# Decoder layer on one core: a written-out step order, and PSUM banks handed out oldest reader first

## The chip, the core and the metric

The kernel runs on one NeuronCore of a Trainium2 chip. Its engines are TensorE (PE in the profile; its weight loads are shown as PEld), VectorE (DVE), ScalarE (ACT), GpSimd (POOL) and SyncE (SP, which issues DMAs). Each engine takes its instructions strictly in program order and waits on semaphores. The metric is the device time of one execution in microseconds (us). The kernel before takes 331.63 us (median of 2 runs, 331.49 to 331.76).

## What is computed

One pre-norm decoder layer on x of shape (4, 512, 128), 16 heads of 8, with a context of 77 rows per batch:

```python
x = x + self_attention(layernorm(x))          # causal, 16 heads, D = 8, biases on q, k, v, out
x = x + cross_attention(layernorm(x), ctx)    # 77 keys, padding mask, no biases
x = x + moe(layernorm(x))                     # 8 experts 128x128, top 2 of softmax(max(gate, 1e-4))
# moe: w = max(p, 0.1) / (sum of the two chosen); y = sum_e w_e * (x @ W_e + b_e) / 2
```

## The kernel before

All of it runs from on-chip memory. Queries and keys are split into three bfloat16 parts and stacked by DMAs, so that one matmul of 64 rows gives scores of float32 quality. The softmax subtracts an exact row maximum: a first pass of score matmuls (`peak`, in the first half of batch 0 `tile_peak`, for cross-attention `xpeak`) is reduced by VectorE to row maxima, these are split (`split_peaks`), transposed (`turn_peaks`) and written by DMA as extra rows into the query stack. Then `scores` gives the transposed scores, ScalarE takes their exp into `probs` (L884), GpSimd zeroes the causal half (L773) and `values` multiplies by V. `xscores` (exp at L891) and `xvalues` do the same for cross-attention, with a ring of six `xprobs`.

The program is a list of steps (kind, batch, index). Every engine's code walks the same list, `SCHEDULE`, and does its own part of each step, so the list alone fixes the order on TensorE, VectorE, ScalarE, GpSimd and SyncE. Per batch the steps are:
- `ln_stats` (VectorE, then `rstd` on GpSimd, L733), `ln_norm` (VectorE, L961), `turn_x` (TensorE transposes, ScalarE copies): one layer norm; index 0 ahead of self-attention, 1 ahead of cross-attention, 2 ahead of the experts.
- `project_q`, `project_k`, `project_xq` (TensorE; ScalarE casts the high part at L834 or L843, GpSimd subtracts), `split_q`, `split_k`, `split_xq` (ScalarE casts the middle part at L848, GpSimd makes the low one, SyncE issues six DMAs at L652 as the parts come). `project_v`.
- `peak`, `scores`, `values`, `take_mix` (ScalarE), `mix`, `turn_mix`, `add_attention` (the residual sum, L1040).
- `xpeak` x6, `split_xpeaks`, `turn_xpeaks` (two DMAs), `xscores` x8, `xvalues` x4, `xmix` x2, then `turn_mix` and `add_attention` with index 1.
- `gate`, `choose` (a chain of 20 small VectorE operations, one small exp on ScalarE in it), `expert` x8 (TensorE product at L1347, VectorE `yw` product at L1091), `turn_gate`, `expert_bias`, `sum_experts` x4 (GpSimd at L784 and L787; two of batch 3 on VectorE), `store`.

There is one `xq_stack` for all batches: `split_xq` of a batch waits for the last `xvalues` of the batch before.

`plan()` makes the list before the program is built. It simulates the engines with a table of costs (`COSTS`), keeps eight chains of steps with priorities (`ORDER`, `GAIN`), takes the step that could start first or weighs most, and puts in `warm` steps (1 to 8 filler matmuls at L1150, read by nobody) where it expects TensorE idle and its clock in danger. It also hands out the 8 PSUM banks: a step takes a bank that the simulation says is free, with the fewest free neighbours, the one freed last among them. `peak`, `xpeak`, `scores` and `xscores` take two neighbouring banks. TensorE waits ahead of a step until the last reader of the bank is done (`bank_free`).

## Time and profile before

| | |
|---|---|
| median of 2 runs | 331.63 us (331.49 to 331.76) |
| the profiled execution's own time | 330.84 us |
| its span, first to last instruction | 329.0 us |
| mean granted TensorE clock | 0.935 |
| filler matmuls in the program (8 at its start not counted) | 78 |

The profile page gives busy time by engine, a strip of the span in 40 slices, and groups of instructions by source line. Busy time of TensorE counts pipelined matmuls, so merged rows overlap a little. The trace answers further questions: what an engine waited for, who did what in a stretch of time, and busy time by stage. A granted clock of 1.00 is TensorE at 2.4 GHz, 0.5 is 1.2 GHz; values between are means.

### The profile page before, as it was taken

The page shows a single profiled execution, that of the slowest core. Times are in us where ns is not written, and L with a number is a line of the kernel's source. Part 1 is how long each engine was busy: PE and PEld are TensorE (multiplying, and loading weights), DVE is VectorE, ACT ScalarE, POOL GpSimd, SP SyncE. Part 2 cuts the span into 40 slices and gives each one's busy share as a digit, 9 for nine tenths or more (in the row PEclk, how much of TensorE's full clock was granted, in tenths as well). Part 3 has the DMA queues.
Part 4 walks back from the last instruction along what each step waited for, and adds up shares of the span by engine and source line. Part 5 has one row for each costly group of instructions (what it writes and reads, how often), then busy time and mean ns, then how long its engine had stood idle before and what let it go on. Part 6 is the DMA issues. An engine that isn't in the chain of part 4 may idle for free.

```text
span 329.0 us, 6395 instructions
## 1 busy us (share of the span) xinstructions
PE 271.7 (83%) x2445; PEld 127.7 (39%) x2458; DVE 237.8 (72%) x522; ACT 167.7 (51%) x220; POOL 136.8 (42%) x203
## 2 busy tenths in 40 slices
PE   7798798887989888988878997986987767991891
PEld 3495343342543343433534352433424213350540
DVE  6599888976889798858986938396447933553476
ACT  4551575679748568598378778104561045110000
POOL 7194363337635354115131335537214280068033
PEclk9999999999999999999999999799579997597596
DMA  3843440001501251003000020100003001000000
GB/s 87 226 105 105 108 127 22 3 4 48 147 3 49 72 144 31 6 2 96 7 4 2 1 52 0 50 0 20 18 0 99 0 5 34 1 0 21 11 1 32
DMA packets 19918, 14.32 MB, mean 44 GB/s; under 512 B 2704, under 2 KB 19888, under 8 KB 19888
## 3 DMA queue, kind: packets, MB, share of 16 engines
q1 hardware_dynamic: 19584, 13.66, 15.5%
q8 instruction: 19, 0.31, 0.4%
q10 hardware_dynamic: 304, 0.26, 0.3%
q14 instruction: 11, 0.09, 0.1%
HBM read 2.58 MB, written 1.05 MB: 11 GB/s over the span
## 4 chain that ended last, share of the span: by engine, by line
PE 40%; DVE 31%; ACT 10%; POOL 8%; issue 5%; DMA 3%; SPq 1%; ACTq 1%; DVEq 0%; POOLq 0%
PE banks L1297 7%; DVE peaks L986 6%; PE banks L1130 5%; ACT probs L884 5%; DVE xpeaks L1000 5%; POOL yw L784 5%; PE banks L1317 4%; PE banks L1122 4%; DVE peaks L994 4%; PE banks L1347 3%; DVE normed L961 3%; PE banks L1118 3%; PE banks L1279 3%; DVE yw L1091 2%; PE banks L1229 2%
## 5 line engine op out<-in xcount | busy, mean ns | idle before, releaser
L986 DVE TENSOR_REDUCE peaks<-banks 128x2 f32<-128x768 f32 (+3 forms) x77 | 83.1, 1120 | 18.3 <-PE banks L1234 18.0
L884 ACT ACTIVATE probs<-banks 128x1024 f32<-128x1024 f32 x80 | 79.7, 1026 | 27.1 <-PE banks L1279 24.9
L773 POOL TENSOR_SCALAR_AFFINE_SELECT probs<-probs 128x512 f32<-128x512 f32 (+1 forms) x80 | 44.0, 550 | 77.9 <-ACT probs L884 77.8
L784 POOL TENSOR_TENSOR yw<-yw 128x512 f32<-128x512 f32 (+2 forms) x42 | 34.5, 822 | 49.2 <-DVE yw L1091 30.6
L1297 PE MATMUL banks<-probs,v_s 128*18 128x256 f32 (+3 forms) x512 | 43.3, 444 | 0.7 <-POOL probs L773 0.5
L891 ACT ACTIVATE xprobs<-banks 77x1024 f32<-77x1024 f32 x32 | 31.2, 1017 | 16.2 <-PE banks L1307 16.0
L1347 PE MATMUL banks<-expert_w_s,normed_t 128*128 128x512 f32 x64 | 34.5, 656 | 5.2 <-DVE yw L1091 4.1
L1279 PE MATMUL banks<-q_stack,k_stack 64*128 64x512 bf16 (+3 forms) x256 | 30.4, 301 | 7.0 <-ACT probs L884 3.1
L1229 PE MATMUL banks<-causal_slot,pick_slot 64*128 64x128 bf16 (+2 forms) x308 | 25.5, 243 | 6.7 <-ACT probs L884 2.8
L1234 PE MATMUL banks<-k_stack,q_stack 62*128 62x128 bf16 (+3 forms) x224 | 27.6, 296 | 0.0
L1000 DVE TENSOR_REDUCE xpeaks<-banks 128x12 f32<-128x924 f32 (+1 forms) x24 | 22.6, 1004 | 5.1 <-PE banks L1249 5.1
L1091 DVE TENSOR_TENSOR yw<-banks,g_comb 128x512 f32<-128x512 f32 x32 | 21.0, 685 | 7.1 <-PE banks L1347 4.2
L961 DVE TENSOR_SCALAR normed<-state,moments,rstd 128x128 f32<-128x128 f32 x48 | 16.6, 445 | 11.4 <-POOL rstd L733 11.3
L1317 PE MATMUL banks<-xprobs,xv_s 77*18 77x512 f32 x128 | 19.4, 681 | 4.1 <-ACT xprobs L891 3.6
L1150 PE MATMUL banks<-ones_b 128*128 128x512 bf16 x65 | 21.3, 436 | 0.9 <-issue 0.8
L1279 PEld LDWEIGHTS banks<-q_stack,k_stack 64*128 64x128 bf16 x256 | 9.2, 94 | 32.1 <-issue 10.9
L1130 PE MATMUL banks<-ident,normed 128*128 128x128 f32 x48 | 9.2, 322 | 13.2 <-DVE normed L961 13.1
L1229 PEld LDWEIGHTS banks<-causal_slot,pick_slot 64*128 64x128 bf16 x308 | 11.5, 94 | 21.6 <-ACT probs L884 5.9
L1347 PEld LDWEIGHTS banks<-expert_w_s,normed_t 128*128 128x128 f32 x64 | 11.6, 205 | 20.8 <-issue 8.1
L815 ACT COPY normed_t<-banks 128x512 f32<-128x512 f32 x12 | 7.0, 586 | 24.1 <-PE banks L1130 24.0
L1297 PEld LDWEIGHTS banks<-probs,v_s 128*18 128x18 f32 x512 | 11.2, 98 | 18.8 <-issue 13.6
L733 POOL TENSOR_TENSOR rstd<-var,minus_half 128x4 f32<-128x4 f32 x12 | 12.6, 1049 | 10.0 <-DVE var L953 10.0
(161 smaller groups left out, 407.9 us busy)
## 6 DMA issues: line engine op xcount, KB each, us to landing
q_stack<-parts_q SPq DMA_DIRECT2D x24, 128.0 KB, 2.4
k_stack<-parts_k SPq DMA_DIRECT2D x24, 128.0 KB, 2.4
xq_stack<-parts_x SPq DMA_DIRECT2D x24, 128.0 KB, 2.4
state<-in_x SPq DMA_DIRECT2D x4, 256.0 KB, 4.5
out<-state SPq DMA_DIRECT2D x4, 256.0 KB, 2.3
expert_w_s<-in_expert_w SPq DMA_DIRECT2D x1, 512.0 KB, 4.4
xk_stack<-parts_x SPq DMA_DIRECT2D x6, 77.0 KB
q_stack<-peaks_t ACTq DMA_DIRECT2D x16, 8.0 KB
```

The source lines that it names most:

```text
L773: gp.affine_select(out=v, in_=v, compare_op=ALU.is_ge, fill=0.0, base=0, pattern=pattern, channel_multiplier=-1).then_inc(causal_done, 1)
L784: link(gp.tensor_tensor(y[:, 0:n], y[:, 0:n], y[:, n:2 * n], ALU.add))
L884: ac.activation(probs[:, grp % 2, 2 * u:2 * u + 2, :], both_banks(step), ACT.Exp, scale=SCALE).then_inc(taken_of(step), 1)
L891: ac.activation(xprobs[0:S2, n % XPROBS:n % XPROBS + 2, :], both_banks(step)[0:S2], ACT.Exp, scale=SCALE).then_inc(taken_of(step), 1)
L986: ve.tensor_reduce(peaks[:, f, t, heads[0]:heads[0] + n].rearrange("p a s -> p s a"), both_banks(step)[:, :, 0:n * width].rearrange("p s ( ...
L1000: ve.tensor_reduce(xpeaks[:].rearrange("p s t a -> p s (t a)")[:, :, lo:hi], both_banks(step)[:, :, 0:(hi - lo) * S2].rearrange("p s (h k) ...
L1229: te.matmul(diagonal, in_slot(pick_slot, s)[:, 128 * c:128 * c + 128], in_slot(causal_slot, s)[:, c].unsqueeze(1).broadcast_to([SLOT, n, 1 ...
L1234: last = te.matmul(bank_of(step, s)[:, width * i:width * i + width], in_slot(q_stack, s, MAX_ROW)[:, b % 2, 4 * f + p, 128 * t:128 * t + 128],
L1279: last = te.matmul(bank_of(step, s)[:, col:col + n], in_slot(k_stack, s)[:, b % 2, p, 128 * kt:128 * kt + 128], in_slot(q_stack, s)[:, b % ...
L1297: last = te.matmul(bank_of(step)[32 * j:32 * j + 2 * VW, 128 * kt:S], padded(v_s[:, b % 2, kt], 4 * grp + j), probs[:, grp % 2, slot, col: ...
L1317: last = te.matmul(bank_of(step)[32 * j:32 * j + 2 * VW, :], padded(xv_s[0:S2, b], 4 * k + j), xprobs[0:S2, (H * b + 4 * k + j) % XPROBS], ...
L1347: te.matmul(bank_of(step), normed_t[2][:, 128 * t:128 * t + 128], expert_w_s[:, 4 * half:4 * half + 4].rearrange("d e f -> d (e f)"), star ...
```

## The change

The planner is gone. `ORDER` is a string with one letter per step, in the order in which all engines walk them; a digit is a step of that many filler matmuls. `chains()` sorts the steps into eleven chains, one per letter: n (first layer norm, projections, splits), p (peaks), s (scores), a (values, take_mix), m (mix, add_attention, second layer norm, project_xq, split_xq), l (xpeak, turn_xpeaks), y (xscores), c (xvalues, xmix, add_attention, third layer norm, gate, choose), e (expert), u (turn_gate, expert_bias, sum_experts, store), x (context). The steps are the same ones, 505 of them; the fillers go from 78 in 30 places to 62 in 20. A bank is now the one whose last reader stands furthest back in the order. What the engines do in a step is unchanged.

```diff
-COSTS = {
-    "ln_stats": (0, (("dve", 1.45, 0.1), ("pool", 1.0, 0.1))), "ln_norm": (0, (("dve", 1.05, 0.15),)),
...
+ORDER = ("n47n1nnnnnnnnnpppppppppppppppppppnppp11pp1pnn3pppnnppssnpppsspspspnppssaasspnpappappaaaspspspssppaspasapssnppx"
...
+         "lllllulleceuleecuyy3ycccy1yc3yuuycecueyucececuecuceec3e4ccc24u525ueuueueu2e3ueeeeu7uu")
...
+    c = {letter: [] for letter in "npsamlyceux"}
...
+        c["m"] += [("mix", b, 0), ("mix", b, 1), ("turn_mix", b, 0), ("add_attention", b, 0)] + norm(b, 1)
+        c["m"] += [("project_xq", b, 0), ("split_xq", b, 0)]
+        c["l"] += [("xpeak", b, u) for u in range(len(XPEAKS))] + [("split_xpeaks", b, 0), ("turn_xpeaks", b, 0)]
+        c["y"] += [("xscores", b, n) for n in range(PAIRS)]
...
+            c["c"] += [("xvalues", b, g)] + [("xmix", b, g // 2)] * (g % 2)
+        c["c"] += [("turn_mix", b, 1), ("add_attention", b, 1)] + norm(b, 2) + [("gate", b, 0), ("choose", b, 0)]
+        c["e"] += [("expert", b, u) for u in range(2 * T)]
+        c["u"] += [("turn_gate", b, 0), ("expert_bias", b, 0)] + [("sum_experts", b, t) for t in range(T)] + [("store", b, 0)]
...
-                i = min(fit, key=lambda i: (crowd(i), -frees[i])) if fit else min(range(len(frees)), key=lambda i: frees[i])
...
+    def oldest(width):
+
+        return min(range(BANKS + 1 - width), key=lambda i: (max(released[i:i + width]), i))
+
+    for n, letter in enumerate(ORDER):
+        if letter.isdigit():
+            step = "warm", n, int(letter)
+            place[step] = oldest(1)
+            before[step] = (last[place[step]],)
+            steps.append(step)
+            continue
+        step = next(left[letter])
...
+        if has_bank(step):
+            width, pair = 1 + (kind in BOTH), kind in ("values", "xvalues")
+            i = oldest(width)
...
+            for x in range(i, i + width):
+                last[x], released[x] = (i, takes[i]), held if pair else n
...
```

What it moves, at three places. Line numbers of the new kernel are lower by about 258; a row is an instruction, or several alike.

GpSimd, end of its program. `rstd` is that of batch 3's last layer norm; four `yw` and `state` rows are one `sum_experts`. Before, from this `rstd` on:

```order
L733 TENSOR_TENSOR rstd<-var,minus_half 128x4
L784 TENSOR_TENSOR yw<-yw 128x512
L784 TENSOR_TENSOR yw<-yw 128x256
L784 TENSOR_TENSOR yw<-yw 128x128
L787 TENSOR_TENSOR state<-yw,state 128x128
L784 TENSOR_TENSOR yw<-yw 128x512
L784 TENSOR_TENSOR yw<-yw 128x256
L784 TENSOR_TENSOR yw<-yw 128x128
L787 TENSOR_TENSOR state<-yw,state 128x128
L438 UNCONDITIONAL_BRANCH
```

Now, from the same `rstd`, the first twelve rows:

```order
L475 TENSOR_TENSOR rstd<-var,minus_half 128x4
L526 TENSOR_TENSOR yw<-yw 128x512
L526 TENSOR_TENSOR yw<-yw 128x256
L526 TENSOR_TENSOR yw<-yw 128x128
L529 TENSOR_TENSOR state<-yw,state 128x128
L526 TENSOR_TENSOR yw<-yw 128x512
L526 TENSOR_TENSOR yw<-yw 128x256
L526 TENSOR_TENSOR yw<-yw 128x128
L529 TENSOR_TENSOR state<-yw,state 128x128
L526 TENSOR_TENSOR yw<-yw 128x512
L526 TENSOR_TENSOR yw<-yw 128x256
L526 TENSOR_TENSOR yw<-yw 128x128
```

Two sums stood behind this `rstd`, the last two of GpSimd's in batch 3. Now there are four: batch 2's last two have moved from ahead of it to behind it. The `rstd` of batch 2's last layer norm has moved ahead of all four sums of batch 1 in the same way.

ScalarE, where batch 2's cross queries are made. `parts_x<-banks` is the high part, `parts_x<-full_x` the middle one that `split_xq` sends; `probs` are the exps of batch 3's scores. Before:

```order
L834 CAST parts_x<-banks 128x512
L835 COPY full_x<-banks 128x512
L815 COPY normed_t2<-banks 128x512
L906 COPY mixed_t<-banks 128x512
L884 ACTIVATE probs<-banks 128x1024 x3
L909 ACTIVATE g_exp<-g_shifted 128x32
L884 ACTIVATE probs<-banks 128x1024 x7
L912 COPY comb_t<-banks 32x128
L848 CAST parts_x<-full_x 128x512
```

Now:

```order
L576 CAST parts_x<-banks 128x512
L577 COPY full_x<-banks 128x512
L645 COPY mix_t<-banks 128x512
L590 CAST parts_x<-full_x 128x512
L603 COPY peaks_t<-banks 16x512
```

Ten exps and four other instructions between the two casts have gone behind them; the copy of batch 1's last `xvalues` (`mix_t`) is what is left between.

TensorE, where batch 3's `xscores` begin (`xq_stack,xk_stack`). Before, from the first one on (`ones_b` are fillers, `xprobs,xv_s` is `xvalues`, `gate_w_s` is batch 2's gate, `ident,normed` its turn):

```order
L1307 MATMUL banks<-xq_stack,xk_stack 77x512 x6
L1150 MATMUL banks<-ones_b 128x512 x5
L1317 MATMUL banks<-xprobs,xv_s 18x512 x4
L1307 MATMUL banks<-xq_stack,xk_stack 77x512 x4
L1150 MATMUL banks<-ones_b 128x512 x2
L1130 MATMUL banks<-ident,normed 128x128 x4
L1317 MATMUL banks<-xprobs,xv_s 18x512 x4
L1122 MATMUL banks<-gate_w_s,normed_t2 128x8 x4
```

Now:

```order
L872 MATMUL banks<-ident,normed 128x128 x4
L1049 MATMUL banks<-xq_stack,xk_stack 77x512 x4
L892 MATMUL banks<-ones_b 128x512 x3
L1049 MATMUL banks<-xq_stack,xk_stack 77x512 x2
L864 MATMUL banks<-gate_w_s,normed_t2 128x8 x4
L1059 MATMUL banks<-xprobs,xv_s 18x512 x4
```

Batch 2's turn now stands ahead of the first `xscores` and its gate ahead of the first `xvalues`, where it stood behind the second one. `choose`, the experts of batch 2 and its bias follow earlier with it.

## Rows read from the trace of the kernel before

**Rows 1.** The page's busy time by engine, share of the span, instructions.
```profile
PE 271.7 (83%) x2445; PEld 127.7 (39%) x2458; DVE 237.8 (72%) x522; ACT 167.7 (51%) x220; POOL 136.8 (42%) x203
```

**Rows 2.** Busy us (instructions) by stage; then granted clock, DMA share, GB/s.
```profile
0.00:157.00 157.00, 135.86 (x1478) 66.97 (x1488) 128.57 (x242) 104.57 (x135) 72.20 (x115) 1.00 0.27 73
157.00:189.00 32.00, 28.27 (x337) 12.13 (x331) 27.25 (x55) 21.33 (x26) 8.61 (x14) 1.00 0.01 3
189.00:228.00 39.00, 33.34 (x286) 15.84 (x288) 23.34 (x53) 17.05 (x25) 19.66 (x29) 0.96 0.09 23
228.00:246.00 18.00, 15.31 (x74) 6.13 (x70) 9.17 (x43) 10.90 (x15) 4.05 (x5) 0.72 0.05 15
246.00:267.00 21.00, 15.20 (x119) 7.54 (x120) 18.27 (x41) 2.20 (x5) 9.36 (x12) 1.00 0.15 40
267.00:304.00 37.00, 27.41 (x121) 11.07 (x117) 15.64 (x53) 10.55 (x14) 17.11 (x24) 0.81 0.03 10
304.00:329.00 25.00, 16.33 (x46) 7.99 (x46) 15.56 (x41) 1.07 (x3) 5.81 (x8) 0.70 0.06 18
```

**Rows 3.** Waits in total: who waited for whom, us, times, longest us.
```profile
PE banks L1130 <- DVE normed L961: 13.1, 6, 7.8
DVE normed L961 <- POOL rstd L733: 11.3, 4, 4.8
```

**Rows 4.** Timeline 291 to 304 us: start, us, engine, line, operation [idle before it].
```profile
291.22 0.69 DVE L1040 TENSOR_TENSOR state<-banks,state 128x512 f32<-128x512 f32 x1 [0.40 <-PE banks L1122]
...
297.39 0.86 DVE L948 BATCH_NORM_STATS2 stats<-state 128x6 f32<-128x128 f32 x4
...
298.69 0.26 DVE L953 TENSOR_SCALAR var<-moments 128x4 f32<-128x4 f32 x1
...
302.72 1.02 POOL L733 TENSOR_TENSOR rstd<-var,minus_half 128x4 f32<-128x4 f32 x1
...
303.78 1.12 DVE L961 TENSOR_SCALAR normed<-state,moments,rstd 128x128 f32<-128x128 f32 x4 [4.83 <-POOL rstd L733]
```

**Rows 5.** Timeline of TensorE, the ends and starts of the cross rounds.
```profile
187.77 1.04 PE L1317 MATMUL banks<-xprobs,xv_s 77*18 77x512 f32 x8
188.74 0.66 PE L1130 MATMUL banks<-ident,normed 128*128 128x128 f32 x4
...
213.32 0.81 PE L1249 MATMUL banks<-xk_stack,xq_stack 62*128 62x77 bf16 x36
...
227.62 0.84 PE L1307 MATMUL banks<-xq_stack,xk_stack 64*77 64x512 bf16 x6
...
244.67 1.05 PE L1317 MATMUL banks<-xprobs,xv_s 77*18 77x512 f32 x8 [1.23 <-ACT xprobs L891]
...
253.38 0.81 PE L1249 MATMUL banks<-xk_stack,xq_stack 62*128 62x77 bf16 x36
...
266.61 0.84 PE L1307 MATMUL banks<-xq_stack,xk_stack 64*77 64x512 bf16 x6 [1.69 <-DMA xq_stack<-xpeaks_t]
...
281.51 1.91 PE L1317 MATMUL banks<-xprobs,xv_s 77*18 77x512 f32 x8
```

**Rows 6.** Timeline of ScalarE: batch 3's first three cross exps, merged.
```profile
267.09 2.84 ACT L891 ACTIVATE xprobs<-banks 77x1024 f32<-77x1024 f32 x3 [3.42 <-PE banks L1307]
```

**Rows 7.** Timelines of ScalarE and SyncE, batch 2's cross queries.
```profile
192.79 0.59 ACT L834 CAST parts_x<-banks 128x512 bf16<-128x512 f32 x1 [1.40 <-issue]
...
206.79 0.61 ACT L848 CAST parts_x<-full_x 128x512 bf16<-128x512 f32 x1
...
193.45 15.81 SPq L652 DMA_DIRECT2D xq_stack<-parts_x  x6
```

**Rows 8.** The page's group of `values`: count, busy us, mean ns, idle ahead.
```profile
L1297 PE MATMUL banks<-probs,v_s 128*18 128x256 f32 (+3 forms) x512 | 43.3, 444 | 0.7 <-POOL probs L773 0.5
```

**Rows 9.** Groups of TensorE in the first 157 us: idle ahead, and who ended it.
```profile
L1279 PE MATMUL banks<-q_stack,k_stack 64*128 64x512 bf16 (+3 forms) x184 | 22.0, 302 | 4.6 <-DVE peaks L986 2.5 <-ACT probs L884 1.8
L1229 PE MATMUL banks<-causal_slot,pick_slot 64*128 64x128 bf16 (+2 forms) x264 | 21.8, 242 | 6.1 <-ACT probs L884 2.8 <-DVE peaks L986 2.3 <-DMA k_stack<-parts_k 0.8
```

330 lines of the change are left out of this document (37 added, 293 removed).

## The prediction

> **What bounds the kernel now.** I read the page's totals first [rows 1]: TensorE is busy 271.7 of 329.0 us and VectorE 237.8. Neither is full, so order can still pay. Then the busy time stage by stage [rows 2]. I cut the span at events of the cross-attention, since that is a serial chain: `xq_stack` has one copy, so a batch's query parts can be written only when the batch before has used its last `xscores`. The reader should see two regimes. Up to 157 us TensorE is busy 135.9 of 157 and VectorE 128.6, at granted clock 1.00. After 189 us both engines have holes, the clock falls as low as 0.70, and the end is set by a chain from engine to engine. Third came the waits in total [rows 3]: TensorE waited 13.1 us in six places for a layer norm, and VectorE 11.3 us in four for GpSimd's `rstd`. Last, the order of time around those waits [rows 4 to 7].
>
> Batch 3's last layer norm shows it best [rows 4]. The residual sum it needs is written at 291.22 + 0.69 = 291.9 us. Its `rstd` starts at 302.72 and the normalization at 303.78, which is 11.9 us later. Two queues are at fault. VectorE has four `yw` products of batch 2 ahead of the statistics (297.39). GpSimd has batch 2's last expert sums ahead of the `rstd`, though the statistics were ready at 298.69 + 0.26 = 298.95. So 3.8 us is GpSimd's queue and the rest mostly VectorE's.
>
> **The change, part by part.** It adds and removes no work but fillers, 78 against 62. Everything else is position, so I count stage by stage along the cross-attention chain.
>
> Term 1, from batch 3's first `xscores` to its last normalization: before 266.61 [rows 5] to 303.78 [rows 4], 37.2 us. In the new order batch 2's gate and choice stand directly behind the third `xscores`, three experts of batch 2 stand ahead of `add_attention`, and statistics and `rstd` follow it at once, with two `sum_experts` ahead instead of four. Estimate of the parts:
> - First `xscores` to the end of the last `xvalues`, 16.8 us before (281.51 + 1.91 - 266.61 [rows 5]): eight exps at 0.95 (three merged in 2.84 [rows 6]) are 7.6. Around them I put 0.5 until the first starts, 0.8 for a small exp and one 0.59 copy between them, two stops of about 1.05 where the ring of six waits for a product, and the last product at 1.05 [rows 5]. That is 12.1.
> - To the residual sum, 8.5 before (283.4 to 291.9): two copies at 0.59 [rows 7], two transposes at 0.66 and a product at 1.05 [rows 5], the sum 0.69 [rows 4], the mix and one expert product in the way, about 0.8 each, put by the sum and by the product. That is 5.8.
> - To the normalization, 11.9 before: statistics 1.6 (297.39 to 298.95), `rstd` 1.02 [rows 4], 0.2 for the hops. That is 2.8. Queued behind that wait on VectorE is one `yw`, on TensorE the turn and the gate; nothing else waits for them.
>
> Together 20.7 against 37.2, a gain of 16.5. The stretch ran at granted clock 0.81 [rows 2] and part of that will stay, so I take **-14** and keep -9 (VectorE's queue not gone) and -16.5 as bounds. From the normalization on, the orders are alike apart from one expert, 25.2 us to the span's end: **0**.
>
> Term 2, from batch 1's last `xvalues` (187.77) to batch 2's first `xscores` (227.62 [rows 5]), 39.9 us. ScalarE casts the first query parts at 192.79 but the middle part at 206.79, behind ten long exps; SyncE's six DMAs therefore spread over 15.81 us [rows 7], and the first `xpeak` runs at 213.32 [rows 5]. Now the cast stands directly behind the cross copy. From batch 3's round I read what the way then takes: last `xvalues` 244.67 to xpeak 253.38, 8.7 us [rows 5]. So 25.6 becomes about 8.7, 17 less. But it can't all be kept: the work that lay there must run between `xpeak` and `xscores` instead. I counted TensorE's steps there: 10 `scores` at 0.38 (22.0 us for some 57 of them [rows 9]), 8 `values` at 0.87 (43.3 for 48, with overlap taken off [rows 8]), 4 experts put at 1.0 by `xvalues`, 6 `xpeak` at 0.3 (0.81 for three) [rows 5], and 4.5 for four transposes at 0.66 and two products put at 1.0 [rows 5], in sum 21.1. At the 87% busy share of the first 157 us that is 24, where 14.3 were used before. 8.7 + 24 = 32.7 against 39.9: -7. As part of the count hides under a 3 us DMA wait, I take **-8**; bounds 0 (TensorE full there) and -11.
>
> Term 3, batch 2's own `xscores` to its last `xvalues`, 227.62 to 244.67 [rows 5], 17.1 us at granted clock 0.72 [rows 2]. Batch 1's choice no longer lies inside. By the sum of term 1 it could be 12.1; one copy, statistics and a turn stay in: **-3**, bounds 0 and -5. From there to batch 3's first `xscores` (21.9 us) the new order puts `project_xq` behind the last `xvalues`, about +0.8, and takes a `yw` and a bias sum out of VectorE's way, about -1.3: **0**.
>
> Term 4, batch 1's round. Batch 0's gate and choice are moved ahead of batch 1's last `xvalues`, and with what else moved I count 7.5 us more VectorE work before it, 2.8 of ScalarE and 2 of TensorE. VectorE has 32.0 - 27.25 = 4.75 us free in that stage [rows 2]: if it absorbs all it can, 2.8 are left; I take **+4**, bounds 0 and +7.5. What is late by it is the whole chain.
>
> Term 5, the banks and the first 157 us. TensorE idled 4.6 us ahead of `scores` and 6.1 ahead of `peak` there, nearly all for ScalarE or VectorE to empty a bank [rows 9]. By the two orders, `scores` and `peak` steps took 187 banks before, 37 of them with at most two TensorE steps between the bank's last use and this one; now it is 2 of 203, and the commonest distance is four steps where it was three. I take **-3**, bounds 0 and -10; a reader that is itself full gives nothing back. Moving `context_keys` later and `project_v`, `ln_stats` of batch 1 into VectorE's hole before the first peaks cancel to nothing visible: VectorE stays the reader that is waited for.
>
> Fillers: none of them stand any more between batch 0's first turned peaks and batch 3's second `xscores`; 34 did. I cost this at nothing, because denser real work covers it. Without that cover the clock gives way, which is the rival on the other side.
>
> Sum: -14 - 8 - 3 + 4 - 3 = -24. The span goes from 329.0 to 305.0. Its run took 330.84, so 1.84 lies around the span: 306.8. The median of the runs shown is 331.63, 0.8 above that run: **307.6 us**, say 307.5.
>
> **Rivals.**
> - *Only the tail pays.* TensorE is already full in the middle (busy 33.3 of 39 us in 189 to 228 [rows 2]), so shifting work inside it changes nothing: terms 2, 3 and 5 zero, term 4 hidden. 331.6 - 14 = 317.6. For it: the matmul count is the same. Against: 15% idle there and a chain with a 14 us hole. Chance 0.20.
> - *Nearly every bound is met.* -16.5 - 11 - 5 - 6 + 2 = -36.5: 295.1. For it: TensorE's 271.7 us of busy work [rows 1] would still fit. Chance 0.15.
> - *The change does little.* Batch 1's round comes later by its full 7.5, and two expert sums on GpSimd now stand among the causal selects, so `values` wait as long as the `rstd` did here, 3.8 us [rows 4]: 331.6 - 14 + 7.5 + 3.8 = 328.9, within 2%. Chance 0.07.
> - *Slower: the clock gives way.* From 189 to 267 us TensorE was busy 33.3 + 15.3 + 15.2 at granted 0.96, 0.72 and 1.00 [rows 2], which is 58.2 us of work at full clock. With no fillers there, a lower mean clock c makes it 58.2/c. The 24 us gained are gone when 58.2/c = 63.8 + 24, so c = 0.66; at 0.5 it is 116 us, and the kernel takes about 336 + 24 = 360. What speaks against it: 1.00 held to 189 us with only a few fillers, and dips came where TensorE idled again and again (1.23 us ahead of the product at 244.67 [rows 5], 7.8 ahead of a turn [rows 3]). Chance 0.03. The Trainium skill says in "TensorE: Matmul & The Clock Gate", section "What's actually happening", that "the default state is throttled, and activity releases the throttle". By that rule alone fewer fillers speak against this change; the trace agrees so far as the granted clock is 0.70 in the last 25 us, where real work is thin, but there the new order keeps its fillers.
>
> **How the numbers follow.** Likeliest case 0.55, 302 to 313 us; the rivals 0.20, 0.15, 0.07, 0.03. A measurement of this kernel tells about 2% from no change, so faster means under 325.0. The first three cases lie there: 0.90; within 2% 0.07; slower 0.03. The range runs from the edge of the second rival to past the first: 297 to 320.
>
> **What would show it.** In the new trace: batch 1's last `xvalues` near 189 (term 4 and 5 cancel), batch 2's first `xpeak` near 198, its `xscores` near 221, batch 3's first `xscores` near 257, its last normalization near 280, with under 4 us from residual sum to normalization; ScalarE's two casts of batch 2 within 3 us; TensorE's idle time for bank readers down. Wrong would be a granted clock under 0.8 in the middle, a first `xpeak` of batch 2 later than 205, or a normalization again waiting for GpSimd.

## The result, and the profile after

The changed kernel takes **293.65 us** (median of 11 runs, 292.39 to 297.98) beside 331.09 us for the kernel before (10 runs, 326.75 to 333.76): a ratio of 0.8901, 95% interval 0.8858 to 0.8945. Here and below, medians are of all runs, while ratios leave out runs in a slower state, over 1.5% above the fastest of the same kernel, so a ratio can differ a little from the quotient of two medians. The forecast was 307.5 us with a range of 297 to 320. The side was right, the size was not: the change won 37 us where 24 were forecast.

Its page gives a span of 291.9 us. Busy time by engine, against [rows 1]:

```profile
PE 261.9 (90%) x2438; PEld 124.4 (43%) x2442; DVE 236.0 (81%) x522; ACT 166.2 (57%) x220; POOL 135.5 (46%) x203
```

VectorE, ScalarE and GpSimd do the same work as before, to 2 us. Busy time by stage, cut at the events that [rows 2] were cut at (same columns):

```profile
0.00:146.50 146.50, 134.44 (x1473) 65.93 (x1478) 127.95 (x242) 102.76 (x135) 71.54 (x114) 1.00 0.29 78
146.50:179.00 32.50, 31.27 (x351) 13.81 (x343) 29.61 (x76) 23.61 (x31) 9.13 (x15) 1.00 0.01 4
179.00:207.00 28.00, 26.21 (x264) 12.72 (x260) 22.08 (x47) 15.44 (x21) 19.88 (x29) 1.00 0.12 31
207.00:221.00 14.00, 12.84 (x67) 4.78 (x67) 9.29 (x39) 9.40 (x12) 1.57 (x3) 0.76 0.06 19
221.00:242.00 21.00, 16.71 (x120) 8.56 (x116) 15.30 (x33) 3.92 (x7) 11.79 (x15) 0.84 0.16 40
242.00:264.00 22.00, 20.79 (x110) 9.02 (x111) 13.48 (x47) 9.97 (x13) 10.21 (x15) 1.00 0.04 13
264.00:292.00 28.00, 19.60 (x69) 9.57 (x68) 18.29 (x42) 1.07 (x3) 11.40 (x16) 0.85 0.06 20
```

In the first stage TensorE does 134.4 us of work in 146.5, where it did 135.9 in 157: its idle time there fell from 21.1 to 12.1 us. TensorE's timeline at the ends and starts of the cross rounds, against [rows 5]:

```profile
178.06 1.05 PE L1059 MATMUL banks<-xprobs,xv_s 77*18 77x512 f32 x8
...
186.08 0.59 PE L991 MATMUL banks<-xk_stack,xq_stack 62*128 62x77 bf16 x24
...
204.92 0.63 PE L1049 MATMUL banks<-xq_stack,xk_stack 64*77 64x512 bf16 x4
...
220.14 1.05 PE L1059 MATMUL banks<-xprobs,xv_s 77*18 77x512 f32 x8
...
229.94 0.82 PE L991 MATMUL banks<-xk_stack,xq_stack 62*128 62x77 bf16 x36 [1.71 <-DMA xq_stack<-parts_x]
...
241.55 0.63 PE L1049 MATMUL banks<-xq_stack,xk_stack 64*77 64x512 bf16 x4 [0.57 <-DMA xq_stack<-xpeaks_t]
```

With these starts the 37 us can be laid out by the terms of the forecast (us; minus is time won):

| stretch | before | after | change | forecast |
|---|---|---|---|---|
| start to batch 1's last `xvalues` (terms 4 and 5) | 187.77 | 178.06 | -9.7 | +1 |
| to batch 2's first `xscores` (term 2) | 39.9 | 26.9 | -13.0 | -8 |
| to batch 2's last `xvalues` (term 3) | 17.1 | 15.2 | -1.8 | -3 |
| to batch 3's first `xscores` | 21.9 | 21.4 | -0.5 | 0 |
| to batch 3's last normalization (term 1) | 37.2 | 22.3 | -14.9 | -14 |
| to the end of the span | 25.2 | 28.1 | +2.9 | 0 |

The timeline from batch 3's residual sum on, all engines, against [rows 4]:

```profile
260.47 0.69 DVE L782 TENSOR_TENSOR state<-banks,state 128x512 f32<-128x512 f32 x1 [0.21 <-PE banks L864]
...
261.19 0.87 DVE L690 BATCH_NORM_STATS2 stats<-state 128x6 f32<-128x128 f32 x4
...
262.77 1.02 POOL L475 TENSOR_TENSOR rstd<-var,minus_half 128x4 f32<-128x4 f32 x1 [1.00 <-DVE var L695]
...
263.76 2.61 POOL L526 TENSOR_TENSOR yw<-yw 128x512 f32<-128x512 f32 x3
263.83 3.16 DVE L703 TENSOR_SCALAR normed<-state,moments,rstd 128x128 f32<-128x128 f32 x4
...
267.04 1.11 PE L872 MATMUL banks<-ident,normed 128*128 128x128 f32 x4 [2.52 <-DVE normed L703]
```

The 11.9 us from the sum to the normalization are now 2.7. But the four writes that took 1.12 us [rows 4] take 3.16, beside three `yw` sums on GpSimd that did not run there before. That is 2.0 of the 2.9 us lost in the last line of the table. Waits in total, against [rows 3]:

```profile
PE banks L872 <- DVE normed L703: 3.2, 3, 2.5
DVE normed L703 <- POOL rstd L475: 1.1, 1, 1.1
```

VectorE's 11.3 us of waiting for `rstd` are 1.1. ScalarE's and SyncE's timelines for batch 2's cross queries, against [rows 7]: the two casts now start 2.3 us apart instead of 14.0, and the six DMAs go out in 3.76 us instead of 15.81.

```profile
177.45 0.59 ACT L576 CAST parts_x<-banks 128x512 bf16<-128x512 f32 x1
...
179.79 0.62 ACT L590 CAST parts_x<-full_x 128x512 bf16<-128x512 f32 x1
...
179.17 3.76 SPq L394 DMA_DIRECT2D xq_stack<-parts_x  x6
```

And TensorE's groups of `scores` and `peak` in the first 146.5 us, against [rows 9]. Idle time ahead of `peak` fell from 6.1 to 1.9 us; ahead of `scores` it stayed, but 1.6 us of it now wait for a DMA.

```profile
L971 PE MATMUL banks<-causal_slot,pick_slot 64*128 64x128 bf16 (+2 forms) x264 | 21.8, 243 | 1.9 <-DMA k_stack<-parts_k 0.9 <-ACT probs L626 0.5
L1021 PE MATMUL banks<-q_stack,k_stack 64*128 64x512 bf16 (+3 forms) x184 | 20.1, 301 | 4.5 <-DMA q_stack<-peaks_t 1.6 <-ACT probs L626 1.6 <-DVE peaks L728 0.6
```

### The profile page after: what moved, and what is told of

It is laid out like the page before. It is cut to its first block, busy times and chain, and to the rows that moved or that the text cites. A ratio compares the mean times of both kernels' runs of the same rounds, so it can differ in the third digit from the quotient of the medians.

```text
span 291.9 us, 6376 instructions
## 1 busy us (share of the span) xinstructions
PE 261.9 (90%) x2438; PEld 124.4 (43%) x2442; DVE 236.0 (81%) x522; ACT 166.2 (57%) x220; POOL 135.5 (46%) x203
## 4 chain that ended last, share of the span: by engine, by line
PE 51%; DVE 23%; ACT 10%; DMA 5%; issue 5%; SPq 2%; POOL 2%; ACTq 1%; DVEq 0%
PE banks L1039 9%; PE banks L1089 7%; ACT probs L626 5%; PE banks L1059 5%; PE banks L864 5%; DVE peaks L736 4%; PE banks L1021 4%; PE banks L872 4%; PE banks L860 3%; DVE peaks L728 3%; DVE xpeaks L742 3%; DVE normed L703 3%; PE banks L971 3%; PE banks L1049 3%; PE banks L892 2%
## 5 line engine op out<-in xcount | busy, mean ns | idle before, releaser
L626 ACT ACTIVATE probs<-banks 128x1024 f32<-128x1024 f32 x80 | 78.5, 1028 | 19.5 <-PE banks L1021 19.1
L1089 PE MATMUL banks<-expert_w_s,normed_t 128*128 128x512 f32 x64 | 35.3, 655 | 0.7 <-DVE xpeaks L742 0.7
L1021 PE MATMUL banks<-q_stack,k_stack 64*128 64x512 bf16 (+3 forms) x256 | 28.0, 300 | 5.4 <-DMA q_stack<-peaks_t 1.6
L833 DVE TENSOR_TENSOR yw<-banks,g_comb 128x512 f32<-128x512 f32 x32 | 21.6, 687 | 11.0 <-PE banks L1089 10.9
L557 ACT COPY normed_t<-banks 128x512 f32<-128x512 f32 x12 | 7.1, 588 | 26.6 <-PE banks L872 25.2
L1021 PEld LDWEIGHTS banks<-q_stack,k_stack 64*128 64x128 bf16 x256 | 9.3, 94 | 25.4 <-issue 10.7
L1059 PE MATMUL banks<-xprobs,xv_s 77*18 77x512 f32 x128 | 18.6, 654 | 1.3 <-ACT xprobs L633 0.7
L703 DVE TENSOR_SCALAR normed<-state,moments,rstd 128x128 f32<-128x128 f32 x48 | 17.5, 464 | 1.1 <-POOL rstd L475 1.1
L1039 PEld LDWEIGHTS banks<-probs,v_s 128*18 128x18 f32 x512 | 10.7, 97 | 17.2 <-issue 12.4
L892 PE MATMUL banks<-ones_b 128*128 128x512 bf16 x58 | 16.9, 425 | 0.4 <-issue 0.3
L1089 PEld LDWEIGHTS banks<-expert_w_s,normed_t 128*128 128x128 f32 x64 | 11.3, 204 | 8.6 <-issue 6.3
L482 POOL TENSOR_TENSOR full_q<-full_q,parts_q 128x512 f32<-128x512 f32 x4 | 4.6, 1158 | 19.6 <-ACT full_q L586 19.6
```

The costliest lines, as they stand in the source:

```text
L626: ac.activation(probs[:, grp % 2, 2 * u:2 * u + 2, :], both_banks(step), ACT.Exp, scale=SCALE).then_inc(taken_of(step), 1)
L1021: last = te.matmul(bank_of(step, s)[:, col:col + n], in_slot(k_stack, s)[:, b % 2, p, 128 * kt:128 * kt + 128], in_slot(q_stack, s)[:, b % ...
L1039: last = te.matmul(bank_of(step)[32 * j:32 * j + 2 * VW, 128 * kt:S], padded(v_s[:, b % 2, kt], 4 * grp + j), probs[:, grp % 2, slot, col: ...
L1059: last = te.matmul(bank_of(step)[32 * j:32 * j + 2 * VW, :], padded(xv_s[0:S2, b], 4 * k + j), xprobs[0:S2, (H * b + 4 * k + j) % XPROBS], ...
L1089: te.matmul(bank_of(step), normed_t[2][:, 128 * t:128 * t + 128], expert_w_s[:, 4 * half:4 * half + 4].rearrange("d e f -> d (e f)"), star ...
```

## Experiments: the order or the banks

Every order below is made from two lists of steps, `NEW` (the changed kernel's) and `OLD` (the one before, with its fillers), by two helpers: `spliced(first, then, at)` takes `first` up to step `at` and then what is left of `then`; `moved(steps, what, behind)` takes steps out and puts them in behind another. Banks go by the new rule unless it is said otherwise. In seven profiles (the first four here, n_norm1_late, n_split_late and n_norm_alone) the granted clock was 0.50 for a while from about 12 us on, and all that follows is 1.7 to 2.3 us later (the early dip; see the last section). Where starts are compared across kernels this is said.

**b_old_lru: of the change only the bank rule.**

```diff
-    order = renumbered(NEW)
+    order = renumbered(OLD)
```

> The order of before, with its fillers, and of the change only the new rule for banks (the bank whose readers stand furthest back in the order; scores and peak steps take a bank used at most two TensorE steps earlier 33 times in 206 instead of 37 in 187). Open is what made the first xpeak of batch 1 start at 146.2 us instead of 156.7. Theory order: the bank rule alone gives little, that xpeak stays at 155 to 157, 329 to 332 us. Theory banks: most of the 10.5 us come with the rule, xpeak at 147 to 150, 321 to 324 us.

**n_planner_banks: only the order.** The new order walks through the old planner's simulation, which hands out the banks.

```diff
-            i = oldest(width)
+                i = min(fit, key=lambda i: (crowd(i), -frees[i])) if fit else min(range(len(frees)), key=lambda i: frees[i])
```

> The new order, but the banks handed out by the planner's old rule. scores and peak steps take a bank used at most two TensorE steps earlier 20 times in 200 instead of 2 in 203. Theory order: within 2 us of the new kernel, 293 to 296 us, first xpeak of batch 1 at 146 to 148. Theory banks: it gives back most of the first 10.5 us, 301 to 304 us, xpeak at 154 to 157.

Measured: the bank rule alone is **slower**, by 2 to 4%: 339.2 us, ratio 1.0301 (1.0195 to 1.0407). The order alone takes 296.75 us, ratio 0.8976 (0.8875 to 0.9078), an interval that overlaps the changed kernel's: by the time of the whole, the new rule gains nothing that these runs can show. Batch 1's first `xpeak` was reduced at 156.7 us before and 146.2 after; here at 166.7 and 149.6, or about 165 and 147 without the early dip. TensorE's groups of `peak` and `scores` up to there, for b_old_lru (L1051, L1101) and then n_planner_banks (L1255, L1305):

```profile
L1051 PE MATMUL banks<-causal_slot,pick_slot 64*128 64x128 bf16 (+2 forms) x264 | 22.7, 250 | 8.4 <-DVE peaks L808 4.4 <-ACT probs L706 2.6 <-ACT full_k L666 0.7
L1101 PE MATMUL banks<-q_stack,k_stack 64*128 64x512 bf16 (+3 forms) x184 | 22.3, 305 | 4.7 <-DVE peaks L808 3.8 <-ACT probs L706 0.6
```

```profile
L1255 PE MATMUL banks<-causal_slot,pick_slot 64*128 64x128 bf16 (+2 forms) x264 | 21.8, 243 | 3.1 <-DMA k_stack<-parts_k 1.5 <-ACT probs L910 0.9 <-DVE peaks L1012 0.5
L1305 PE MATMUL banks<-q_stack,k_stack 64*128 64x512 bf16 (+3 forms) x184 | 20.1, 301 | 4.0 <-DMA q_stack<-peaks_t 1.5 <-ACT probs L910 1.4 <-ACT full_q L870 0.6
```

Neither theory had a loss from the bank rule. In the old order the two groups idle 13.1 us with it, against 10.7 with the planner's banks [rows 9]; in the new order 6.4 with it and 7.1 with the planner's. So the rule is worth 1 us by that point in the order that was written for it, and costs some 8 in the other. Of these 8, 5.9 come between batch 1's first peak and its first `xpeak` (109.6 us with it, 103.8 before), where the granted clock was 1.00 in both; ahead of that peak this profile also ran at 0.80 from 34 to 51 us, so what is the rule's there is not known. The bank that was taken longest ago in the order is not the one that is empty first in time. That is an argument from these rows; which bank is late was not traced, and the idle time of these two groups accounts for only 2.4 of the 8 us.

**h1_old_then_new and h2_new_then_old: half the order each**, cut at batch 1's first `xpeak`.

```diff
-    order = renumbered(NEW)
+    order = renumbered(spliced(OLD, NEW, ("xpeak", 1, 0)))
```

```diff
-    order = renumbered(NEW)
+    order = renumbered(spliced(NEW, OLD, ("xpeak", 1, 0)))
```

> The order of before up to the first xpeak of batch 1, from there the new order without the steps already done; banks by the new rule. If the gains of the two halves are independent, this keeps the 26.9 us won behind that xpeak and lacks the 10.5 won ahead of it: 303 to 306 us. Rival: the later part's gain rests on what the new early order had left or done, and under 20 us of it are seen: over 311 us.

> The new order up to the first xpeak of batch 1, from there the order of before without the steps already done; banks by the new rule. Independent halves: only the 10.5 us ahead of that xpeak, 319 to 322 us, xpeak at 146. Rival: the early gain is work pushed behind that xpeak, which comes back later: over 325 us.

Measured: 313.22 us, ratio 0.9518 (0.9425 to 0.9612), and 324.17 us, ratio 0.9869 (0.9783 to 0.9956). Both medians are higher than independent halves were priced: in h1 the bank rule's cost in its old half was not in the price, in h2 the early dip was not. Taken from cut to last sum, the halves are independent: the old rest takes 167.3 us (before), 166.6 (b_old_lru) and 166.2 (h2), the new rest 140.7 (after) and 140.5 (h1), whatever stands ahead. The early 10.5 us are real, and they are not work pushed back.

## Experiments: the first 157 us and term 4

**n_norm1_late: batch 1's first layer norm put back** behind the tile peaks.

```diff
-    order = renumbered(NEW)
+    order = moved(NEW, [("project_v", 0, 0), ("ln_stats", 1, 0)], ("tile_peak", 0, (1, 2, 3)))
+    order = moved(order, [("ln_norm", 1, 0)], ("turn_peaks", 0, 0))
+    order = moved(order, [("turn_x", 1, 0)], ("peak", 0, (1, 1)))
+    order = moved(order, [("project_q", 1, 0), ("project_k", 1, 0)], ("peak", 0, (1, 3)))
...
```

> The new order with one early piece put back: project_v of batch 0 and the statistics of batch 1's first layer norm stand behind the 24 tile peaks again, batch 1's normalization behind the first turned peaks, its transposes and projections where they stood before the change. The prediction had this piece at nothing. In the profiles before and after, VectorE wrote that normalization at 32.8 and 27.9 us, and the first peak of batch 1 was reduced at 52.9 and 48.7. Theory hole: the piece filled a hole of VectorE at 16 us and is most of those 4.2 us: first peak of batch 1 at 51.5 to 53 (a later start of the whole kernel taken off), 296.5 to 298 us. Rival, the early gain is spread over the whole early order: under 1 us, 293 to 295 us.

Measured: 297.61 us, ratio 0.9067 (0.8994 to 0.914). Batch 1's first peak was reduced at 52.2 us. h2, which has the new order there and the same early dip, has it at 50.9: the piece is worth 1.2 us at that point, between the two theories. The median is 4 us up, but its profile has the early dip, and not all of that is this piece.

**n_context_early: the six context steps put back** behind the tile peaks.

```diff
-    order = renumbered(NEW)
+    order = renumbered(moved(NEW, [("context_keys", 0, 0), ("split_context", 0, 0)] + [("context_values", b, 0) for b in range(4)], ("tile_peak", 0, (1, 2, 3))))
```

> The new order with the six context steps (keys, split, four values) back behind the tile peaks. Theory: they hold up VectorE by 1.1 us and ScalarE by 2 us ahead of batch 1's first projections, and batch 1's first peak is reduced 1 to 2 us later: 294.5 to 297 us. Rival, nothing waits for them: within 0.5 us, 293 to 294.5 us.

Measured: 299.78 us, ratio 0.9148 (0.9051 to 0.9245), above both. The early timeline of n_context_early:

```profile
30.33 1.40 PE L976 MATMUL banks<-ctx_s,xwk_s 128*128 128x308 f32 x2
31.52 1.92 PE L980 MATMUL banks<-xwv_s,ctx_s 128*77 128x128 f32 x8
...
34.72 4.16 SPq L474 DMA_DIRECT2D xk_stack<-parts_x  x6
...
38.76 1.23 DVE L808 TENSOR_REDUCE peaks<-banks 128x8 f32<-128x1024 f32 x1 [5.28 <-PE banks L1056]
```

The same reduction in the changed kernel:

```profile
33.91 5.28 DVE L728 TENSOR_REDUCE peaks<-banks 128x8 f32<-128x1024 f32 x5 [1.28 <-PE banks L976]
```

VectorE now idles 5.3 us ahead of the second half's first peak, which starts 4.9 us later. Four queues stand in the way: 3.3 us of context products on TensorE, three operations on VectorE, six casts and copies on ScalarE ahead of batch 1's normalized copy, and six DMA issues of 4.16 us on SyncE ahead of batch 1's query parts. Batch 1's first peak comes at 55.1 us against 48.7, the last sum at 292.1 against 286.9.

Not all of this is the context steps. The granted clock fell here before they began. It was 0.68 from 25 to 30 us, and then, in the first row below, 0.50. The other two rows are from the profile of n_waits_fill (further down), whose steps up to here are exactly the changed kernel's: its clock fell in the same place, and the same peak came late with no context step ahead of it.

```profile
30.00:33.00 3.00, 3.00 (x11) 2.23 (x10) 2.94 (x8) 0.13 (x1) 0.00 (x0) 0.50 0.00 0
```

```profile
30.00:33.00 3.00, 2.32 (x8) 1.37 (x7) 2.54 (x7) 0.59 (x1) 0.00 (x0) 0.50 0.00 0
...
37.56 2.36 DVE L812 TENSOR_REDUCE peaks<-banks 128x8 f32<-128x1024 f32 x2 [4.92 <-PE banks L1060]
```

Against that profile the context steps cost 1.2 us at this peak (38.76 against 37.56) and 2.8 at batch 1's first one (55.07 against 52.25). The medians say more: 6 us, and the fastest of the four runs, 298.99 us, is slower than all 17 of the changed kernel (up to 297.98). So the piece costs something, forecast at nothing, and its size lies between some 3 and 6 us.

**p2_old_to_xpeak0: order and banks of before up to batch 0's first `xpeak`**, then the new order with the planner's banks.

```diff
-    for step in NEW:
+    for step in spliced(OLD, NEW, ("xpeak", 0, 0)):
```

> The order and the banks of before up to batch 0's first xpeak, from there the new order, its banks handed out by the planner's old rule as in the run of the new order with those banks (296.75 us there). In the profiles before and after, that xpeak was reduced at 110.9 and 101.8 us. Theory local: what was lost ahead of it stays lost and nothing more, the xpeak at 111, batch 1's first xpeak at 156 to 158, 304 to 307 us. Rival: the new order behind it catches up, as TensorE and VectorE have room there: under 300 us.

Measured: 302.57 us, ratio 0.9224 (0.9143 to 0.9304), between the two theories. That `xpeak` was reduced at 111.0 us, batch 1's first at 154.9 (156.7 before), so 9 of the 10.5 us are won ahead of batch 0's first `xpeak` and stay won.

**n_gate0_late: term 4 undone.**

```diff
-    order = renumbered(NEW)
+    order = renumbered(moved(NEW, [("gate", 0, 0), ("choose", 0, 0), ("turn_gate", 0, 0)], ("xvalues", 1, 3)))
```

> The new order with batch 0's gate, choice and its transpose put back behind batch 1's last xvalues. Term 4 priced them ahead of it at most of 4 us. If that was right, batch 1's last xvalues comes 3 us or more earlier than 179.2 us, though batch 0's experts behind it come later. Rival: VectorE had the room, the last xvalues comes less than 1 us earlier, and the kernel is no faster or slower by the choice's 5 us now ahead of the first expert, 294 to 299 us.

Measured: 308.01 us, ratio 0.938 (0.9298 to 0.9462), 9 us above the rival's upper end. From its timelines of TensorE and ScalarE:

```profile
178.33 1.05 PE L1139 MATMUL banks<-xprobs,xv_s 77*18 77x512 f32 x8
...
186.73 0.40 PE L1156 MATMUL banks<-ident,g_comb 128*32 128x128 f32 x1 [6.35 <-DVE g_comb L903]
...
187.32 0.61 ACT L670 CAST parts_x<-full_x 128x512 bf16<-128x512 f32 x1
```

Batch 1's last `xvalues` is no earlier (178.33 against 178.06): VectorE had the room, and term 4 was 0. Put behind it, the choice's 5 us chain stops TensorE for 6.35 us at `turn_gate`, and the cast of batch 2's queries stands behind `comb_t` on ScalarE. It starts 7.5 us later than in the changed kernel, and the granted clock was 0.76 from 186 to 200 us, which is in the median too. So an early choice goes with term 2 rather than against it: put here, directly ahead of the cast, it takes back 7.5 us of it. A place behind the cast was not tried.

## Experiments: the middle

**n_split_late: the cast of batch 2's queries and four `xpeak` back.**

```diff
-    order = renumbered(NEW)
+    order = moved(NEW, [("split_xq", 2, 0)], ("scores", 3, (2, 4)))
+    order = renumbered(moved(order, [("xpeak", 2, k) for k in range(4)], ("scores", 3, (3, 1))))
```

> The new order with batch 2's query casts on ScalarE put back behind six exps and a mix (to behind scores 4 of group 2 of batch 3) and its first four xpeaks behind two more groups of scores. Term 2 as predicted: these casts are what opened the middle; the first xpeak comes 8 to 10 us later than 186.5 and the first xscores 6 to 9 later than 206.8: 300 to 303 us. Rival: TensorE is full there, and the work that stood ahead of the xscores now stands ahead of the xpeaks; under 3 us of it reach the first xscores: 293.5 to 296.5 us.

Measured: 306.72 us, ratio 0.923 (0.9126 to 0.9335). Timelines of ScalarE and TensorE:

```profile
195.33 0.64 ACT L670 CAST parts_x<-full_x 128x512 bf16<-128x512 f32 x1
...
200.88 0.96 PE L1071 MATMUL banks<-xk_stack,xq_stack 62*128 62x77 bf16 x24 [3.84 <-DMA xq_stack<-parts_x]
```

From batch 1's last `xvalues` (180.67 here) to batch 2's first `xscores` (216.28) it takes 35.6 us against 26.9, 8.7 more, and the last sum is later by about as much. So of term 2's 13.0 us, 8.7 hang on where this cast and the `xpeak` behind it stand. TensorE being full there does not hide it: it stops for 3.84 us for the parts. Behind that stop the granted clock was 0.72 up to the first `xscores`, where the changed kernel had 1.00 in this leg. So the 8.7 us are the wait and slower products together; TensorE was busy 14.0 of the last 15.4 us, and at full clock the same work would be some 10 (an estimate, 14.0 x 0.72).

## Experiments: the tail

**n_late_norm: batch 3's last layer norm put back** behind batch 2's experts and sums.

```diff
-    order = renumbered(NEW)
+    order = renumbered(moved(NEW, [("expert", 2, 5), ("sum_experts", 2, 2), ("expert", 2, 6), ("expert", 2, 7), ("sum_experts", 2, 3), ("store", 2, 0), ("ln_stats", 3, 2), ("ln_norm", 3, 2)], ("sum_experts", 2, 1)))
```

> The new order with batch 3's last statistics and normalization put back behind all of batch 2's experts, sums and store, as before the change. Theory queue (term 1's wait was two queues): GpSimd's rstd stands behind two more sums, the normalization starts 4 to 6 us later than 263.8 us, 297 to 299.5 us. Rival: the gain of the tail comes from other moves (batch 2's gate and choice, experts ahead of the residual sum), and this edit costs under 2 us: 293.5 to 295.5 us.

Measured: 298.89 us, ratio 0.9033 (0.8973 to 0.9094). GpSimd's `rstd` waits behind the sums, and VectorE behind it:

```profile
269.03 1.02 POOL L555 TENSOR_TENSOR rstd<-var,minus_half 128x4 f32<-128x4 f32 x1
270.09 1.12 DVE L783 TENSOR_SCALAR normed<-state,moments,rstd 128x128 f32<-128x128 f32 x4 [4.29 <-POOL rstd L555]
```

The normalization starts 6.3 us later than in the changed kernel, but its four writes take 1.12 us instead of 3.16, so 4.2 us reach the transposes (271.26 against 267.04). Theory queue holds, and the other loss shows.

**o_early_norm: the same piece alone, in the order and banks of before.**

```diff
-    for step in OLD:
+    for step in moved(OLD, [("sum_experts", 2, 0), ("ln_stats", 3, 2), ("expert", 2, 3), ("expert", 2, 4), ("ln_norm", 3, 2), ("sum_experts", 2, 1), ("expert", 2, 5), ("expert", 2, 6), ("expert", 2, 7), ("turn_x", 3, 2)], ("add_attention", 3, 1)):
```

> The order and banks of before with one piece of the change: batch 3's last statistics and normalization directly behind its residual sum, with two of batch 2's expert sums ahead of the rstd on GpSimd instead of four. Theory queue: the normalization starts 6 to 9 us earlier than 303.8 us; some 2 us are lost to sums that now run beside it: 324 to 327 us where before is 331. Rival: another step holds it, under 2 us: 329 to 331 us.

Measured: 325.6 us median (319.57 to 328.38), 3.5 us under the 329.14 beside it, without a ratio, since its runs spread so far; the profiled spans are 323.5 and 329.0 us. The normalization starts at 291.9 us instead of 303.8, 11.8 earlier, and half of it is given back. The four writes take 3.15 us again, and TensorE has nine fillers ahead of the gate, sized for the old hole:

```profile
297.91 4.04 PE L1258 MATMUL banks<-ones_b 128*128 128x512 bf16 x9
301.75 1.32 PE L1230 MATMUL banks<-gate_w_s,normed_t 128*128 128x8 f32 x8
```

**n_norm_alone: no product ahead of the normalization.**

```diff
-    order = renumbered(NEW)
+    order = renumbered(moved(NEW, [("ln_norm", 3, 2), ("expert", 2, 5), ("expert", 2, 6), ("expert", 2, 7)], ("ln_stats", 3, 2)))
```

> The new order with one edit: batch 3's last normalization stands directly behind its statistics, and the products of batch 2's experts 5, 6 and 7 behind it (before the edit, 5 and 6 stood between). In the new kernel the four writes of this normalization took 1.28, 0.88, 0.61 and 0.61 us instead of 0.34 each, and GpSimd multiplied and added yw through all of them. Theory port: VectorE and GpSimd hold each other up, and with the products behind the normalization GpSimd has nothing to add meanwhile: the four writes take 0.34 us each, some 1.7 us less, 291 to 292.5 us. Rival, the writes are slow for another reason (their inputs, the new place in the order): they stay at 3 us in sum, 293 to 295 us.

Measured: 297.14 us, ratio 0.8973 (0.8912 to 0.9033), no gain. Its timeline of VectorE and GpSimd:

```profile
268.42 1.11 DVE L783 TENSOR_SCALAR normed<-state,moments,rstd 128x128 f32<-128x128 f32 x4 [1.14 <-POOL rstd L555]
...
273.58 2.66 POOL L606 TENSOR_TENSOR yw<-yw 128x512 f32<-128x512 f32 x3 [0.17 <-POOL state L609]
273.65 1.24 DVE L885 TENSOR_TENSOR g_p<-g_exp,g_inv 128x32 f32<-128x32 f32 x1
```

The writes are down to 1.11 us, as theory port says, and the choice starts 3.3 us sooner behind the normalization. But the last sum of batch 2 now runs beside the choice: a product of 128x32 takes 1.24 us instead of 0.19. Behind the choice TensorE also ran some experts at half clock in this profile (two products in 2.08 us instead of 1.02). The loss moved.

**n_two_waits: the changed kernel with two waits on GpSimd.**

```diff
                     if T * b + t:
                         pool.wait_ge(y_summed, summed_by_pool(T * b + t))
+                    if (b, t) == (2, 2):
+                        pool.wait_ge(norm_ready, NORM[("ln_norm", 3, 2)])
+                    elif (b, t) == (2, 3):
+                        pool.wait_ge(comb_ready, 4)
```

> The new order with two waits added on GpSimd: batch 2's third expert sum waits for batch 3's last normalization, its fourth for batch 3's choice of experts. With the experts' products moved behind the normalization instead, its four writes took 0.34 us each, but GpSimd's next sum then ran beside the choice, whose small products took 1.24, 0.55 and 0.42 us instead of 0.19. Theory port: with both sums out of the way neither is held up, the normalization and the choice are 2 to 3 us shorter, 291 to 292 us. Rival: the sums come late, batch 3's experts wait for yw to come free and give it back: 293 to 296 us.

Measured: 291.02 us, ratio 0.883 (0.8757 to 0.8903).

```profile
264.40 1.11 DVE L787 TENSOR_SCALAR normed<-state,moments,rstd 128x128 f32<-128x128 f32 x4
...
269.60 0.19 DVE L889 TENSOR_TENSOR g_p<-g_exp,g_inv 128x32 f32<-128x32 f32 x1
...
273.75 2.61 POOL L610 TENSOR_TENSOR yw<-yw 128x512 f32<-128x512 f32 x3 [4.92 <-DVE g_comb L907]
```

Both are short. From the residual sum to the start of the last sum it takes 22.8 us against 26.4 in the changed kernel. That is the 2.9 us of the table's last line, and a little more. Of the 3.6, 2.0 are the writes themselves. Another 1.3 lie between them and the choice, where TensorE had idled 2.52 us in the changed kernel and ran its transposes in 1.11 us; here it idled 0.47 and they took 0.65. In the time of the whole the gain is not clear of the noise, as the two ratios' intervals overlap.

## Experiments: the clock

**n_no_fillers: no fillers behind the first normalization.** It leaves out 50 fillers (the expectation's 66 is a miscount; 12 of the 62 stay).

```diff
-    order = renumbered(NEW)
+    order = renumbered([s for n, s in enumerate(NEW) if s[0] != "warm" or n < 10])
```

> The new order with no fillers behind the first normalization, where it has 66; the 12 of the start stay. The prediction's slower rival said the clock gives way where cover is missing. If that cover matters, the granted clock of the last 50 us falls to 0.5 or 0.6 and the kernel takes 299 to 305 us. If waits rather than the clock set the tail, it takes 292 to 296 us, at a lower clock all the same.

Measured: 300.03 us, ratio 0.9067 (0.9007 to 0.9127). The granted clock was 0.66 from 269 us to the end (0.85 in the changed kernel's last 28 us), and the stretch from batch 2's first `xscores` to its last `xvalues` grew by 2.8 us. The cover is worth some 6 us; the slower rival had the kernel 29 us above the one before.

**n_start16: four more fillers at the start.**

```diff
-    order = renumbered(NEW)
+    order = [(s[0], s[1], 8) if n == 1 else s for n, s in enumerate(NEW)]
```

> The new order with 16 fillers instead of 12 ahead of the first transposes. In four of the six profiles so far TensorE had its 12 fillers done at 7.9 us, idled 1.6 us, and ran at a granted clock of 0.50 from 11.5 to 15 us, which put everything behind 1.7 to 2.3 us later; in the other two the fillers ended later and the clock stayed at 1.00. Theory: four more keep it at 1.00 in every execution, 291.5 to 293 us, and the longest runs go away. Rival: the dip has nothing to do with them, 293.5 to 295 us with or without it.

Measured: 294.06 us (291.82 to 299.64), ratio 0.8866 (0.8808 to 0.8924). The profile has no dip, but runs of 297.6 and 299.6 us are still there: inconclusive.

**n_waits_fill: the two waits and 14 fillers in the middle.**

```diff
-    order = renumbered(NEW)
+    order = moved(NEW, [("warm", 9001, 5)], ("xscores", 2, 1))
+    order = moved(order, [("warm", 9002, 5)], ("expert", 1, 3))
+    order = moved(order, [("warm", 9003, 2)], ("xpeak", 3, 2))
+    order = renumbered(moved(order, [("warm", 9004, 2)], ("xpeak", 3, 4)))
```

> The run with the two GpSimd waits (288.9 us span, 291.0 median) plus 14 fillers in four places where TensorE idled 0.7 to 1.8 us between 208 and 234 us, each followed by a stretch at granted clock 0.5 to 0.8. Theory: the fillers hide in the idle time and keep the clock, batch 3's first xscores comes 2 to 3 us earlier than 33.5 us after batch 2's: 288 to 289.5 us median. Rival: the path there is VectorE's and ScalarE's, the slower TensorE work is covered or the fillers add as much as they save: 290.5 to 292 us.

Measured: 289.39 us, ratio 0.8827 (0.8765 to 0.8889). Batch 2's first to batch 3's first `xscores` takes 33.3 us instead of the 34.9 of n_two_waits (both 1.4 more than in the expectation's count), so 1.6 us less where the theory had 2 to 3, and the ratio is that of n_two_waits. So it was run again, beside the changed kernel itself.

> The changed kernel itself, unedited, beside the next one on the same chip: 293 to 295 us, ratio 0.885 to 0.895.

> The version with the two GpSimd waits and the 14 fillers in the middle, once more. By the traces it ends 3.5 us earlier behind the residual sum and 1 to 1.5 us earlier in the middle: 287.5 to 290 us. Rival, its gain is within the scatter of the clock: within 2 us of the changed kernel.

Measured: **293.38 us** (291.33 to 296.28, six runs) for the changed kernel, ratio 0.8881 (0.8815 to 0.8948), and **288.85 us** (288.26 to 291.53, six runs) for this version, ratio 0.8778 (0.8729 to 0.8828). Their medians differ by 4.5 us; the intervals of the ratios still touch. In the traces, batch 2's first to batch 3's first `xscores` takes 33.6 us against 35.1, and the residual sum to the start of the last sum 22.8 against 27.1. In the changed kernel's first profile the former took 36.6: batch 2's round alone took 15.2 us there, at granted clock 0.76 from 207 to 221 us, and 13.7 in the second profile, at 0.88. So the clock alone moves this stretch by about as much as the fillers do. The page's strip of the granted clock for this version is full but for its end:

```profile
PEclk9999999999999999999999999999999999999997
```

## Why the prediction was wrong

The steps that failed, in the order of their size:

- **Terms 4 and 5** gave +1 where -9.7 came, 10.7 us of the 13 missing. The failing sentence is that moving `context_keys` later and batch 1's `project_v` and statistics into VectorE's hole "cancel to nothing visible". Undone, the first costs 3 to 6 us, as nearly as the clock lets it be read, and the second 1.2. By batch 1's first peak the changed kernel is 4.3 us ahead (48.67 against 52.94), and these two pieces, at 2.8 and 1.2 us by the traces, about make that up; by batch 0's first `xpeak` it is 9.0 ahead. Which moved steps won the 4.7 us in between was not tested, and stays open. The bank count on which term 5 rested (37 close reuses to 2) was not the cause: the rule alone is slower, and the order without it keeps all but some 1 us. Its bound of -10 was just about met, by another mechanism. Term 4's +4 was 0: with the choice put back, batch 1's last `xvalues` came no earlier, so VectorE had absorbed it.
- **Term 2** gave -8 with a bound of -11; it was -13.0. The first leg was right, 8.0 us against 8.7. The second was 18.8 against 24: I had divided 21.1 us of counted TensorE work by the mean busy share of the first stage. TensorE was busy for the whole 18.8 us, with less work than counted. The mechanism, the early cast, is shown by n_split_late for 8.7 of the 13.0 us, the clock that it kept at 1.00 included.
- **Behind the last normalization** the forecast was 0 and +2.9 came. "From the normalization on, the orders are alike" was true of the order and not of what runs beside it. Shown by n_two_waits.

What held: term 1 (-14, measured -14.9). Its last part was 2.7 us where 2.8 were counted, and the parts ahead of it 19.6 where 17.9 were, which the allowance for the clock covered. n_late_norm shows GpSimd's queue in it (a wait of 4.29 us); VectorE's was not put back by itself. Term 3 held in sign (-3, measured -1.8, and -3.3 in the changed kernel's second profile). From residual sum to normalization it took under 4 us (2.7), and the casts came within 3 us (2.3). The forecast places all came too late, for the early error is in each of them, and from term 2 on that term's as well: batch 1's last `xvalues` at 178 instead of 189, batch 3's last normalization at 264 instead of 280.

One mark of a wrong forecast did come, a granted clock under 0.8 in the middle (0.76 from 207 to 221 us), and it did not make the kernel slower. Of the rivals, "nearly every bound is met" (295.1 us, chance 0.15) came nearest in time, though its parts were others.

## What to carry to other kernels

Price a moved step by every queue that it stands in, DMA issues too, and look hardest at the start: six small context steps cost 3 to 6 us there. For a stretch that the new order fills, count TensorE's work at full share, not at the old mean. Before laying a difference of a few microseconds between two profiles to a moved step, compare the granted clock up to that step: here it fell in some executions of the very same steps. After removing a wait ask what will now run side by side: here GpSimd's sums came to lie beside VectorE's normalization, and two waits took 3.6 us off the end of the trace.
